# Mixing, normalisation and batch 0's projections in one stage, later batches' projections inside the scan

### What is the reference?

```python
    x = x + gb * _L0_ffn_ref(h, ...)            # two experts per token, weighted
    mod = (_silu(L1_c) @ L1_wmod).reshape(L1_c.shape[0], 6, 1, -1)
    h = _layernorm(x, axis=-1) * (1 + ca) + sa
    x = x + ga * _L1_attn_ref(h, ...)

    def _L1_attn_ref(x, Wq, Wk, Wv, Wg, Wgk1, Wgk2, bgk2, norm_w, Wo):
        q = (x @ Wq).reshape(b, t, h, dk) * scale
        k = (x @ Wk).reshape(b, t, h, dk)
        v = (x @ Wv).reshape(b, t, h, dv)
        gk = jax.nn.log_sigmoid(x @ Wgk1 @ Wgk2 + bgk2) / GATE_LOGIT_NORMALIZER
        def step(S, inp):
            qt, kt, vt, gt = inp
            S = S * jnp.exp(gt)[..., None] + kt[..., None] * vt[..., None, :]
            ot = jnp.einsum('bhk,bhkv->bhv', qt, S)
            return (S, ot)
        _, o = jax.lax.scan(step, S0, (qT, kT, vT, gT))
        g = (x @ Wg).reshape(b, t, h, dv)
        o = o * jax.lax.rsqrt(jnp.mean(o * o, axis=-1, keepdims=True) + EPS) * norm_w
        o = o * (g * jax.nn.sigmoid(g))
        return o.reshape(b, t, vd) @ Wo
```

### Which lines change?

`normalise` and `linear_attention_inputs` go, and so does the tail of `expert_mixture`. A new stage, `mixture_and_inputs`, gathers in halves of a batch, mixes, takes the statistics of each mixed tile while it is in SBUF, normalises, turns and splits batch by batch, and projects batch 0 in three groups of five tiles between the turns. The 15 tiles of each later batch are placed in `linear_attention`: one after every fourth sum of the scan of the batch ahead of it. ScalarE takes their results out; queries, keys, decays and gates have two sets, one per parity of the batch; the weights stay in SBUF as high and low parts for both stages. The query factor in PSUM has one bank instead of two, and two banks are shared by the projections and the sum of squares.

```diff
-def normalise(nc, a, s, x, layer, kind, stage, h=None, parts=False):
...
-            for n in range(NT):
-                for k, dst in enumerate((y1(n), y2(n))):
-                    nc.gpsimd.indirect_dma_start(dst, None, s["rows_y"], bass.IndirectOffsetOnAxis(row_i[:, k, n:n + 1], 0)
-                                                 ).then_inc(gathered[n // TT], 16)
...
-def linear_attention_inputs(nc, a, s):
+GLA_TILES = ([("gk", 0), ("z", 0), ("z", 1)] + [("v", j) for j in range(4)] + [("q", j) for j in range(HG)]
+             + [("k", j) for j in range(HG)] + [("g", j) for j in range(4)])
...
+def gla_product(nc, out, what, j, W, hT, s):
+    if what == "z":
+        return nc.tensor.matmul(out[:, :], s["gWgk2"][:, j * P:(j + 1) * P], s["glow"][:, :], start=True, stop=True)
+    w = LR if what == "gk" else P
+    passes = [(k, x, y) for k in range(DC) for x, y in ((0, 0), (1, 0), (0, 1))]
+    for n, (k, x, y) in enumerate(passes):
+        last = nc.tensor.matmul(out[0:w, :], W[x][:, k, 0:w], hT[y][:, k, :], start=(n == 0), stop=(n == len(passes) - 1))
+    return last
...
+def mixture_and_inputs(nc, a, s, x, out):
...
+            for n in range(HALVES):
+                if n >= 2:
+                    pool.wait_ge(x_ready, PER * (n - 1))
+                for t in range(PER):
+                    at = n * PER + t
+                    for k, dst in enumerate((y1, y2)):
+                        nc.gpsimd.indirect_dma_start(dst[n % 2][:, t, :], None, s["rows_y"],
+                                                     bass.IndirectOffsetOnAxis(row_i[:, k, at:at + 1], 0)
...
+            def turn(b):
+                for t in range(TT):
+                    n = TT * b + t
+                    pe.wait_ge(hn_ready, n + 1)
+                    for c in range(DC):
+                        if t == 0 and b:
+                            pe.wait_ge(whole_ready, DC * (b - 1) + c + 1)
+                        last = nc.tensor.transpose(ps_tr[c][:, t * P:(t + 1) * P], hn[n % 2][:, c * P:(c + 1) * P], ident[:, :])
...
+            turn(0)
+            pe.wait_ge(hT_low, DC)
+            for i, (what, j) in enumerate(GLA_TILES):
+                if what != "z":
+                    pe.wait_ge(lo_ready, GLA_CHUNKS.index((what, j)) + 1)
+                if what == "z" and j == 0:
+                    pe.wait_ge(c_in, 32)
+                    pe.wait_ge(g_evac, GLA_AT["gk", 0] + 1)
+                if i >= 2:
+                    pe.wait_ge(g_evac, i - 1)
+                w = None if what == "z" else W[GLA_CHUNKS.index((what, j))]
+                gla_product(nc, bank[i % 2], what, j, w, [hT(y, 0) for y in two], s).then_inc(g_done, 1)
+                if i % GROUP == GROUP - 1:
+                    turn(i // GROUP + 1)
...
+            def normalised(b):
+                act.wait_ge(rstd_ready, b + 1)
+                for t in range(TT):
+                    n = b * TT + t
+                    if n >= 2:
+                        act.wait_ge(tr_done, n - 1)
+                    nc.scalar.activation(hn[n % 2][:, :], xs[n // PER % 4][:, t % PER, :], ACT.Identity,
+                                         scale=rstd[b % 2][:, t:t + 1], bias=nmr[b % 2][:, t:t + 1]).then_inc(hn_ready, 1)
+            def shifted(b):
+                act.wait_ge(tr_done, TT * (b + 1))
+                for c in range(DC):
+                    n = DC * b + c
+                    if n >= 2:
+                        act.wait_ge(hT_low, n - 1)
+                    nc.scalar.activation(whole[c % 2][:, :], ps_tr[c][:, :], ACT.Identity, scale=modT[:, 1, c, b:b + 1],
+                                         bias=modT[:, 0, c, b:b + 1]).then_inc(whole_ready, 1)
+                    act.wait_ge(whole_ready, n + 1)
+                    nc.scalar.copy(hT(0, b)[:, c, :], whole[c % 2][:, :]).then_inc(hT_hi, 1)
...
+            for b in range(B):
+                for t in range(TT):
+                    weigh(b * TT + t)
+                    for c in later:
+                        high(c)
+                        break
+                    if b and t:
+                        i = GROUP * (b - 1) + t - 1
+                        evacuate(i)
+                        if GLA_TILES[i] == ("z", 1):
+                            log_sigmoid()
+                deviation(b)
+                if b:
+                    for i in range(GROUP * b - 2, GROUP * b):
+                        evacuate(i)
+                if b == 2:
+                    decay()
+                normalised(b)
+                if b == 0:
+                    act.wait_ge(mod_in, 16 * 2 * DC)
+                    act.wait_ge(c_in, 32)
+                shifted(b)
...
+            def mix(n):
+                h, t = divmod(n, PER)
+                b = n // TT
+                one, two_, to = y1[h % 2][:, t, :], y2[h % 2][:, t, :], xs[h % 4][:, t, :]
+                dve.wait_ge(weighed, n + 1)
+                V.scalar_tensor_tensor(out=one, in0=two_, scalar=weight[:, 1, n:n + 1], in1=one, op0=ALU.mult, op1=ALU.add
+                                       ).then_inc(mixed, 1)
+                if n % TT == 0:
+                    dve.wait_ge(g_in[b % 2], 16 * (b // 2 + 1))
+                dve.wait_ge(mixed, 2 * n + 1)
+                V.tensor_tensor(one, one, g[b % 2][:, :], ALU.mult).then_inc(mixed, 1)
+                dve.wait_ge(x_in[h % 4], 16 * (h // 4 + 1))
+                dve.wait_ge(mixed, 2 * n + 2)
+                V.tensor_tensor(to, to, one, ALU.add).then_inc(x_ready, 1)
+                dve.wait_ge(x_ready, n + 1)
+                ch.step(V.bn_stats(st[:, n % TT, :], to))
...
+            def scales(b):
+                p = b % 2
+                ch.settle()
+                for t in range(TT):
+                    last = V.bn_aggr(mv[p][:, t, :], st[:, t, :])
+                last.then_inc(var_ready, 1)
+                dve.wait_ge(var_ready, b + 1)
...
+            for b in range(B):
+                for t in range(TT):
+                    mix(b * TT + t)
+                    for c in later:
+                        low_weights(c)
+                        break
+                scales(b)
+                if b == 1:
+                    log_sigmoid()
+                low(b)
...
 def linear_attention(nc, a, s):
...
+        items = []
+        at_step = {}
+        def put(step, item):
+            at_step.setdefault(step, []).append(len(items))
+            items.append(item)
+        LOG_AT, DECAY_AT, SQUARES_AT = 14, 22, 3
+        for i in range(NB * NV):
+            n, j = divmod(i, NV)
+            b, e = divmod(i, PER_B)
+            if n and j == SQUARES_AT:
+                put(i, ("ms", n - 1, 0))
+            if b + 1 < B and e % 4 == 1 and e // 4 < NGT:
+                put(i, GLA_TILES[e // 4] + (b + 1,))
+        put(NB * NV, ("ms", NB - 1, 0))
+        number = {item: r for r, item in enumerate(items)}
...
                 dve.wait_ge(st_ready, i + 1)
+                dve.wait_ge(q_copied, n + 1)
                 if i >= RING:
                     dve.wait_ge(summed, i - RING + 1)
-                V.tensor_tensor(qs[r][:, :], st[r][:, :], ps_q[n % 2][:, :], ALU.mult).then_inc(qs_ready, 1)
+                V.tensor_tensor(qs[r][:, :], st[r][:, :], ps_q[:, :], ALU.mult).then_inc(qs_ready, 1)
...
+            def log_sigmoid(b):
+                z, na = gdec[b % 2], gsg[b % 2][:, :, 0, :]
+                dve.wait_ge(lg_ready, b)
+                V.scalar_tensor_tensor(out=z[:, :, :], in0=z[:, :, :], scalar=0.0, in1=na, op0=ALU.min, op1=ALU.subtract
+                                       ).then_inc(ls_ready, 1)
...
+                if b + 1 < B and e == LOG_AT + 4:
+                    log_sigmoid(b + 1)
...
+            def fill(r):
+                what, j, b = items[r]
+                if r >= 2:
+                    pe.wait_ge(bank_taken, r - 1)
+                if what == "ms":
+                    n = j
+                    if n == 0:
+                        pe.wait_ge(const_ready, 6 + 2 * P // GPH - 1)
+                    pe.wait_ge(sq_ready, n * 2 + 2)
+                    for w in two:
+                        last = nc.tensor.matmul(bank[r % 2][:, :], mean[:, :], osq[:, w, :], start=(w == 0), stop=(w == 1))
+                    last.then_inc(bank_done, 1)
+                    return
+                if (what, j) == ("z", 0):
+                    pe.wait_ge(bank_taken, number["gk", 0, b] + 1)
+                w = None if what == "z" else W[GLA_CHUNKS.index((what, j))]
+                gla_product(nc, bank[r % 2], what, j, w, [s["ghT"][y][:, b - 1, :, :] for y in two], s).then_inc(bank_done, 1)
...
+                for r in at_step.get(i, ()):
+                    fill(r)
...
+            def copy_q(n):
+                b, h = divmod(n, HG)
+                projected(act, "q", h, b)
+                if n:
+                    weighed(act, n * NV - 1 - (1 if by_pool(n * NV - 1) else 0))
+                nc.scalar.copy(ps_q[:, :], gq[b % 2][:, h, :]).then_inc(q_copied, 1)
...
```

(191 more changed lines are left out.)

340 lines of the change are left out of this document (160 added, 180 removed).

### What did one profiled run look like?

How to read it: one execution, slowest core, us unless ns; L and a number is a source line. 1 busy time by engine, 2 the same in 40 slices (tenths; PEclk the granted TensorE clock), 3 DMA queues, 4 the chain that set the end, 5 groups by cost and what they waited for, 6 DMA issues and landing times. The chain is left out here.

```text
span 3080.8 us, 32467 instructions
## 1 busy us (share of the span) xinstructions
PE 2541.8 (83%) x9340; PEld 1647.5 (53%) x9340; DVE 1799.6 (58%) x2678; ACT 1181.5 (38%) x2381; POOL 988.4 (32%) x1012
## 2 busy tenths in 40 slices
PE   7999769999999985865999990597677775599979
PEld 6788534444444444644888880385122223488857
DVE  4411159999999982633555644433999994511133
ACT  3231047877777771323555541331111112211121
POOL 0111133343334313532000004013999994111010
PEclk9999879999999977967999995699999998799979
DMA  5353356666665526646677656112454444300022
GB/s 175 95 171 106 102 133 169 160 166 160 164 168 155 155 69 222 225 150 237 227 232 230 229 183 206 59 65 74 163 163 173 169 170 137 112 21 27 0 96 69
DMA packets 308578, 445.80 MB, mean 145 GB/s; under 512 B 49912, under 2 KB 132872, under 8 KB 308464
## 3 DMA queue, kind: packets, MB, share of 16 engines
q1 hardware_dynamic: 276608, 397.78, 42.3%
q10 hardware_dynamic: 26416, 28.91, 2.7%
q0 software_dynamic: 5440, 17.70, 1.7%
HBM read 308.04 MB, written 94.32 MB: 131 GB/s over the span
## 5 line engine op out<-in xcount | busy, mean ns | idle before, releaser
L2383 PE MATMUL scan_ps_o<-scan_qs,scan_sel 128*128 128x512 f32 x512 | 296.8, 676 | 128.4 <-DVE scan_qs L2347 101.2
L1149 ACT ACTIVATE attn_probs<-attn_ps_score,attn_nmax 128x512 f32<-128x512 f32 x512 | 343.0, 673 | 6.4 <-DVE attn_nmax L1225 4.3
L2358 DVE TENSOR_TENSOR_SCAN scan_st<-scan_ps_dec,scan_kv 128x512 f32<-128x512 f32 x256 | 305.9, 1210 | 60.7 <-POOL scan_kv L2318 60.6
L2318 POOL TENSOR_TENSOR scan_kv<-scan_vb,gk 128x512 f32<-128x512 f32 x256 | 319.6, 1271 | 18.5 <-DMA scan_vb<-gv 13.0
L1062 PE MATMUL attn_ps_score<-attn_KK,attn_S 128*128 128x512 f32 x512 | 273.8, 535 | 39.8 <-ACT attn_probs L1149 35.2
L2383 PEld LDWEIGHTS scan_ps_o<-scan_qs,scan_sel 128*128 128x128 f32 x512 | 83.5, 199 | 340.1 <-DVE scan_qs L2347 261.9
L1062 PEld LDWEIGHTS attn_ps_score<-attn_KK,attn_S 128*128 128x128 f32 x512 | 99.5, 194 | 219.7 <-ACT attn_probs L1149 194.0
L990 POOL TENSOR_TENSOR attn_masked<-attn_spread,attn_q 128x512 f32<-128x512 f32 x96 | 125.3, 1308 | 271.0 <-DMA attn_spread<-rows 164.1
L1239 DVE SCALAR_TENSOR_TENSOR attn_mixed<-attn_probs,attn_cf,attn_mixed 128x512 f32<-128x512 f32 x256 | 196.7, 768 | 9.0
L1739 POOL DMA_INDIRECT mix_y<-rows_y,moe_row_i x32 | 33.2, 1038 | 449.8 <-DMA rows_y<-moe_y 440.4
L1214 DVE TENSOR_REDUCE attn_raw<-attn_ps_score 128x2 f32<-128x1024 f32 x128 | 155.9, 1218 | 28.2 <-PE attn_ps_score L1064 27.8
(11 more groups left out here) (393 smaller groups left out, 6302.3 us busy)
## 6 DMA issues: line engine op xcount, KB each, us to landing
scan_vb<-gv SPq DMA_DIRECT2D x256, 256.0 KB
moe_raw<-in_L_ffn_gating SPq DMA_DIRECT2D x92, 512.0 KB, 4.8
attn_spread<-rows SPq DMA_DIRECT2D x64, 384.0 KB, 8.7
moe_raw<-in_L_ffn_linear SPq DMA_DIRECT2D x46, 512.0 KB
attn_S<-attn_X SPq DMA_DIRECT2D x64, 256.0 KB, 4.3
attn_S<-attn_Y SPq DMA_DIRECT2D x128, 128.0 KB, 4.2
rows_x<-out_zeros SPq DMA_DIRECT2D x23, 512.0 KB, 7.4
moe_xb<-rows_x SPq DMA_DIRECT2D x23, 512.0 KB, 5.8
```

The costliest lines, as they stand in the source:

```text
L1149: nc.scalar.activation(probs[b][:, at_j, :], ps_score[n][:, j, :], ACT.Exp, bias=nmax[b][:, at_j:at_j + 1], accum_out=Z[b][:, at_j:at_j + ...
L2318: G.tensor_tensor(kv[r][:, :], vb[r][:, :], s["gk"][:, n, :], ALU.mult).then_inc(kv_ready, 1)
L2358: V.tensor_tensor_scan(st[r][:, :], ps_dec[n % 2][:, :], kv[r][:, :], 0.0, ALU.mult, ALU.add).then_inc(st_ready, 1)
L2383: nc.tensor.matmul(ps_o[w][:, :], sel[:, P - GPH - GPH * d:2 * P - GPH - GPH * d], qs[i % RING][:, :], start=(d == 0), stop=(d == HALF - 1 ...
```

### What were the times without the change?

| what | us |
|---|---|
| median of 3 runs (range) | 3078.18 (3070.3 to 3088.92) |
| the profiled execution's own time | 3082.59 |
| its span | 3080.8 |
| TensorE busy in the span | 2541.8 (83%) |
| VectorE busy | 1799.6 (58%) |
| ScalarE busy | 1181.5 (38%) |
| GpSimd busy | 988.4 (32%) |

### Did it help?

| | before | after |
|---|---|---|
| median of 4 runs (range), us | 3078.8 (3070.3 to 3088.92) | 2971.86 (2968.18 to 2976.06) |
| span of the profiled execution, us | 3080.8 | 2966.5 |
| experts' last VectorE instruction to the end of the last split (`hT_lo`) | 122.4 | 148.0 |
| from there to the first scan | 165.0 | 8.5 |
| the scan, to VectorE's last product | 424.9 | 442.3 |

What follows compares the result with a forecast made beforehand. One chain of stages from the experts' end to the first scan (287 us), then a scan with VectorE full, was taken to set the time: 3078 - 129 + 16 = 2965; predicted 2966 us, range 2940 to 3005.

Steps and rivals of the forecast that it cites:

- That the tiles fit between the sums: In the scan: four sums and one projection tile take TensorE 6.3 of VectorE's 6.7 us, so each tile just fits.
- The head, 158 us: Experts' end to first scan: 24 to the first mixed row, 124 for four batches, 10 after; 129 us less than 287.
- That batch 0's tiles lie beside the head: Between experts and first scan: batch 0's projection tiles lie beside the 158 us of other work, even at 1.2 GHz.
- The scan, 16 us: In the scan: 1.3 us a batch for VectorE's logarithm, some 4 for its ScalarE wait; 16 added, with batch seams.

### Why the prediction came out, and which of its steps did not

**The main cause.** The change took 107 us off because the projections of three batches moved from in front of the scan, where nothing else that sets the end ran beside them, into TensorE's idle time between the scan's sums, and those of the first batch beside the stage ahead of it. Before, 165 us lay between the last split of the normalised input and the first scan; after, 8.5 us. With the same tiles in the scan, but in one block for each batch, the kernel took 3057.02 us (one run), 85 us more than with them spread: VectorE waited 65.7 us for TensorE and 32.5 for the logarithms, where with the spread tiles it waits for TensorE not at all and for the logarithms 9.5.

**That the tiles fit between the sums: right.** The estimate was that four sums and a tile take 6.3 of VectorE's 6.7 us, at 0.9 us a sum. The row of the kernel before that it was read from gives 1.0 (six half-sums, two to a sum, in 2.98 us), and with 1.0 nothing would have been left over; in the changed kernel six half-sums right behind a tile took 2.74 us, 0.9 a sum. In the first 227 us of the scan TensorE is busy 204 us, with a granted clock of 0.98, so at its 2.4 GHz level nearly throughout, and VectorE never waits for it directly. With one of each tile's 12 matmuls left the median was 2969.95 against 2971.86 us, so no cost of TensorE's own time in the tiles is seen. In that run's trace VectorE's waits for ScalarE, which copies the tiles out, were 1.5 us in place of 13.8, but its waits for GpSimd's products were 27.0 in place of 12.9.

**The head, 158 us: right in the sum by luck, as two terms missed by 8.5 us each, one up and one down.** The forecast was 24 us to the first mixed row, 124 for the four batches and 10 from there to the first scan. The time from the experts' end to the first scan is 156.5 us. The first mixed row was to come 24 us after the experts, as before; it came after 32.5. What fails there is the assumption that the gathered rows come last, as they used to: now ScalarE and VectorE, which work in order, split a weight chunk ahead of the first row, and that chunk is issued behind eight narrow loads whose issue takes 14.7 us here. With this load issued ahead of them the row came after 27.4 us, still behind the same chunk. The four batches were to take 31 us each; they took 27.7, 34.1, 27.9 and 25.8, 115.5 in all. The second is longest: by the trace VectorE waits 5.86 us in it for a square root that stands on ScalarE behind the first logarithms, with three table loads of 1.28 us in that stretch.

**That batch 0's tiles lie beside the head: right.** With one of 12 matmuls left in each tile the head took 158 us, no less than with all.

**The new stage is longer than the two that it replaces.** From the experts' end to the last split the kernel took 122.4 us before and takes 148.0 now. It holds batch 0's tiles and the splitting of the weights, and each batch now goes through all engines in order before VectorE takes the next. The 25.6 us are paid for by the 156.5 that went between the last split and the first scan (165.0 to 8.5). What joining the stages is worth alone, no run shows.

**The scan, 16 us: right in size (17.4), in part by luck.** The prediction gave 1.3 us a batch to VectorE's logarithm and some 4 to its wait for ScalarE's three functions. Both are in the trace: the three logarithms take 3.7 us, and the waits 4.0, 2.3 and 3.2 us, 13.2 in all. What it had at nothing is 7.3 us of other new waits of VectorE's (4.3 for ScalarE's square roots, 3.0 ahead of products by the queries), and that VectorE waits 4.3 us less for GpSimd's products; the two cancel in part. With nothing of the later batches in it the scan took 423 us, so all of the growth is theirs.

How much of these waits lies on the path stays open. With VectorE's logarithm six steps later its wait vanished and the scan took 440.1 us; but the scan without any edit took 442.4 and 447.2 in two kernels, and 2.3 us are less than these differ. With the tiles cut to one matmul of 12 and the logarithm later, both together, all 16.8 us of new waits were gone, VectorE waited for GpSimd alone, and the scan took 433.5 us, 9 to 14 less. That is still 10.4 us more than without the later batches: VectorE is busy 5.9 us longer, 4.7 of it the three logarithms, and idle 4.5 us longer. Nor did GpSimd make use of all of VectorE's waits: in the change it stood still for 14.0 us until VectorE's scans were done, against 3.6 before. What the stores of the values and GpSimd's waits for its loads add was not tried alone.

**A part of it that the trace shows.** In the change GpSimd stands still while VectorE does its logarithms, 1.23 us each. With the logarithm later, so that VectorE does not wait for it, one of them took 2.25 us while GpSimd was at work, and GpSimd's instruction beside it 1.29 in place of 0.29. The Trainium skill's page "SBUF — State Buffer", section "Who interferes with whom", says that a VectorE instruction with two inputs in SBUF contends with a GpSimd instruction that reads SBUF, and that the order of issue decides which of the two blocks. The trace agrees, with these 1.0 us on each side. Over the three logarithms it is 1.4 us on VectorE and 2.6 on GpSimd. The logarithm is the only VectorE instruction that the change adds to the scan, and it has both inputs in SBUF; the scan and the products read one input from PSUM, and keep their 1.22 and 0.66 us beside GpSimd.

### What carries over to other kernels?

Look for the stage whose engine is the only busy one, and for a later stage in which that engine has gaps: here 12 matmuls fit between every four sums, and spreading them is worth 85 us over doing them in blocks of 15 tiles, which made VectorE wait about 22 us a block for TensorE. Size the gap by back-to-back durations of the engine that takes the work in, and check that its buffers cover the longest single piece. Where two other engines are both full, don't price a wait by its length: with the tiles cut and 16.8 us of VectorE's waits gone by it and by a later logarithm, the scan was 9 to 14 us shorter. And before a difference of a few us is read, see how far the same stage differs between two profiles without an edit to it; here it was 4.8 us of 442.

### What did the runs show of the hardware that was not expected?

A VectorE instruction with two SBUF inputs of 128x1024 took 1.23 us with GpSimd idle, and 1.37 to 2.25 us where GpSimd was multiplying when it began. In the run with the tiles cut to one matmul of 12 and the logarithm later, one that began 0.15 us ahead of GpSimd's product took 1.21 us, and the product 2.18 in place of 1.27.

Eight narrow loads of 4-byte elements kept the queue's engine issuing for 14.7 us, and held back a load of 256 KB that stood behind them. That is no fixed price: single ones took between 0.51 and 5.38 us, and the same eight took 6.7 us in the kernel before. Here the DMA engines moved 352 GB/s over the first 12 us of it, there 151 GB/s; whether this is the cause was not tried.
